# Attention with its mask and position terms added by a TensorE product, keys masked on GpSimd, value copies on ScalarE

## The chip, the cores and the metric

One NeuronCore of a Trainium2 chip runs the whole program. The metric is the time of one execution on the device in microseconds (us), as the median of several runs. The kernel is written by hand for five engines, with an explicit semaphore for every dependence: PE (TensorE), VectorE, ScalarE, GpSimd, and SP, which only issues transfers. Each engine works through its own instructions in order.

## The reference

A batch of B = 64 sequences of S = 32 tokens with D = 128 features passes through two blocks. Their order:

```python
x = x + attn0(cond(x))        # cond: pooling by a small scorer; attn0: 16 heads of 8
x = x + ffn(cond2(x))         # cond2: "context": moving averages, gates; ffn: quantized
x = x + attn1(subject(x))     # subject: x @ W[subject_id] + b; attn1: 16 heads of 8
x = x + moe(category(x))      # category: x @ W[cat_ids] + b; moe: two passes, 6 experts
```

The two attentions are what the change is about. In the first one a token looks back over a window of 128 positions in sequences of 32. So it sees itself and the tokens before it, and the empty positions of the window count with a score of 0 in the softmax and with a value of zero. The second is causal with a position term per head:

```python
# attn0, per head: scores = q.k over the window, 0 where empty, / sqrt(8); softmax; @ v; @ wo.T + bo
# attn1, per head:
scores = einsum(q, k) / sqrt(8) - slope[h] * abs(i - j)     # -inf where j > i
out = softmax(scores) @ v;  out @ Wo.T + bo
```

## The kernel before

All N = 2048 tokens stay in SBUF, features on the partitions: X (the residual), H (the input of the stage). The stages run one after the other: pooling, attention 0, context, FFN, subject product, attention 1, category product, MoE. An engine goes from one stage to the next as soon as its own list allows. "arena" in the profile is one tensor that the stages share; "small" holds scalars per partition.

**Attention** (attention_pe, attention_act, attention_pool, attention_dve, lines 371 to 574) works in PARTS = 8 parts of 256 tokens, 8 sequences each. For part j:

- project (L375, L376): PE makes q and k, 128x256 each, into one bank of PSUM (j % 2).
- expand (L450, L454): ScalarE spreads them to Q2 and K2, 128x1024 each. Q2 has four copies of q, one per group g of heads, each with scale and bias per partition; K2 has four copies of k, each with the other heads masked out by scale hmask and bias kbiases. One score matmul of 128x128 per sequence then gives all 16 heads: rows are (g, query), columns (h, key).
- scores (L397): 8 matmuls, 4 into each of two banks (score_bank); two pairs of banks alternate.
- VectorE's scores (L525, L529 to L532): it adds the bias (K["causal"] in layer 0, K["alibi"] in layer 1) while it moves PSUM to the arena tile S3, in two halves of 512, then takes the row maximum over 32 keys into smax; layer 0 also raises it to at least 0 (L530).
- GpSimd subtracts the maximum (L501), ScalarE takes exp (L465, and exp of the negative maximum in L467 for layer 0's empty positions), VectorE sums and inverts (sums: L536, L539 in layer 0, L540), GpSimd multiplies (L505), VectorE transposes 32x32 blocks (L546).
- mix (L412): 32 small matmuls with the values V3, into bank 7 for parts 0 to 5. Since it is one bank, mix of part j waits for the residual of j-1. ScalarE copies the result to OT (L472), output (L418) is the product with wo, and VectorE's residual (L551) adds it with bo to X.
- values (L382, L384): once per chunk c of 512 tokens (two parts), into bank 2. The copies to V3 (move_v, L489) are 16 of 32x128, 8 by ScalarE (half 0) and 8 by VectorE (half 1).

The order of the work is the order in each engine's function. VectorE's round j is: scores(j), sums(j-1), transpose(j-2), residual(j-3), and in odd rounds move_v. ScalarE's: exp(j), expand(j+2), OT(j-2), in even rounds move_v. PE's: project(j+2), output(j-3), scores(j+1), values, mix(j-2). GpSimd's: subtraction(j), product(j-1). In round 0 VectorE also does other stages' preparation: ctx_weights_dve and ffn_weight_steps_dve in layer 0 (L346 to L356), hot_dve in layer 1 (L1300, L1301).

**Weight loads.** SP loads 64 subject weights of 64 KB in a loop (L1704 to L1706) once the context stage has passed its "somagate" step (L1703), and 64 category weights (L1711, L1712) once PE has finished with the subject weights (L1709), each with an index read from SBUF. Both go to the tensor chosen. own_pe (the subject and category products, L1283) waits for all 64 loads before its first product:

```python
pe.wait_ge(s["hot"], 1)
...
pe.wait_ge(loaded, 16 * B)
```

## Time and profile before

| what | us |
|---|---|
| median of 3 runs | 553.83 |
| lowest, highest | 552.43, 555.88 |
| the profiled execution | 551.82 |
| its span in the profile | 550.0 |

The profile is of one execution. Its span is the time from the first to the last instruction; 1.8 us of the measured time lie around it. Every duration below is of this execution. "L501" is line 501 of the kernel. PE is TensorE's matmul, PEld its weight load, DVE VectorE, ACT ScalarE, POOL GpSimd, SPq the queue in which SP issues transfers. In a timeline a row is a run of like instructions: start, time from the first start to the last end, engine, line, operation, operands, shapes, count, and in brackets the idle time of the engine ahead of it with what ended it. In groups: busy time and mean of one in ns, then the idle time ahead of the group's instructions and what ended most of it. The waiting instruction's time begins after its wait; but an instruction that is held up for a port is shown longer.

### The profile page before, as it was taken

The page shows a single profiled execution, that of the slowest core. Times are in us where ns is not written, and L with a number is a line of the kernel's source. Part 1 is how long each engine was busy: PE and PEld are TensorE (multiplying, and loading weights), DVE is VectorE, ACT ScalarE, POOL GpSimd, SP SyncE. Part 2 cuts the span into 40 slices and gives each one's busy share as a digit, 9 for nine tenths or more (in the row PEclk, how much of TensorE's full clock was granted, in tenths as well). Part 3 has the DMA queues.
Part 4 walks back from the last instruction along what each step waited for, and adds up shares of the span by engine and source line. Part 5 has one row for each costly group of instructions (what it writes and reads, how often), then busy time and mean ns, then how long its engine had stood idle before and what let it go on. Part 6 is the DMA issues. An engine that isn't in the chain of part 4 may idle for free. (4 is left out here: it accounts for less than half of the span.)

```text
span 550.0 us, 9779 instructions
## 1 busy us (share of the span) xinstructions
PE 427.6 (78%) x3438; PEld 331.6 (60%) x3438; DVE 408.0 (74%) x772; ACT 246.8 (45%) x411; POOL 172.5 (31%) x138
## 2 busy tenths in 40 slices
PE   1477677499997596034977886699999999999993
PEld 0155566368774442033455675488888888887882
DVE  6739989876366665977828879748778778879775
ACT  1249777163122448965139868134222233224230
POOL 6642544508877100003302545440112111201011
PEclk9779687699798889555788778699999999999997
DMA  8300000000000111111102222200000000000000
GB/s 312 127 0 2 2 0 2 3 1 1 1 1 1 29 47 45 44 43 44 47 22 58 63 60 60 60 7 0 1 2 0 1 2 1 1 21 1 19 21 19
DMA packets 20635, 16.05 MB, mean 29 GB/s; under 512 B 2288, under 2 KB 19056, under 8 KB 20208
## 3 DMA queue, kind: packets, MB, share of 16 engines
q1 hardware_dynamic: 20592, 15.48, 8.8%
q8 instruction: 27, 0.44, 0.3%
q14 instruction: 16, 0.13, 0.1%
HBM read 14.42 MB, written 1.05 MB: 28 GB/s over the span
## 5 line engine op out<-in xcount | busy, mean ns | idle before, releaser
L1450 ACT ACTIVATE arena<-PS,small 128x512 f32<-128x512 f32 x64 | 44.0, 688 | 117.1 <-PE PS L1375 117.0
L1390 PE MATMUL PS<-t_moe,arena 128*128 128x128 f32 x512 | 69.9, 280 | 2.0 <-DVE arena L1558 2.0
L1390 PEld LDWEIGHTS PS<-t_moe,arena 128*128 128x128 f32 x512 | 65.3, 193 | 9.0 <-DVE arena L1558 5.0
L1558 DVE SCALAR_TENSOR_TENSOR arena<-PS,t_moe,arena 128x512 f32<-128x512 f32 x64 | 48.0, 750 | 26.7 <-issue 19.2
L501 POOL TENSOR_TENSOR arena<-arena,small 128x1024 f32<-128x1024 f32 x16 | 30.7, 1916 | 86.3 <-DVE small L532 52.2
L1578 DVE SCALAR_TENSOR_TENSOR arena<-PS,arena 128x128 f32<-128x128 f32 x192 | 53.7, 343 | 3.8 <-PE PS L1390 3.7
L1373 PE MATMUL PS<-mod_high,powers 128*128 128x512 f32 x128 | 55.9, 437 | 0.0
L397 PE MATMUL PS<-arena 128*128 128x128 f32 x256 | 39.4, 319 | 14.9 <-ACT arena L454 14.9
L1375 PE MATMUL PS<-mod_high,powers 128*128 128x512 f32 x128 | 50.9, 398 | 0.0
L1374 PE MATMUL PS<-mod_low,powers 128*128 128x512 f32 x128 | 50.4, 394 | 0.0
L397 PEld LDWEIGHTS PS<-arena 128*128 128x128 f32 x256 | 38.3, 232 | 18.7 <-ACT arena L454 14.3
L1487 POOL TENSOR_TENSOR arena<-arena 128x512 f32<-128x512 f32 x8 | 8.3, 1042 | 110.5 <-DVE arena L1588 110.5
L914 POOL TENSOR_TENSOR arena<-arena 128x960 f32<-128x960 f32 (+14 forms) x30 | 37.1, 1237 | 8.6 <-DVE arena L976 5.3
L976 DVE TENSOR_TENSOR arena<-PS,arena 128x1024 f32<-128x1024 f32 (+15 forms) x32 | 22.7, 723 | 20.5 <-PE PS L653 8.9
L505 POOL TENSOR_TENSOR arena<-arena,small 128x1024 f32<-128x1024 f32 x16 | 30.7, 1917 | 5.9 <-DVE small L540 5.9
L450 ACT ACTIVATE arena<-PS,small 128x256 f32<-128x256 f32 x64 | 30.8, 561 | 2.2 <-PE PS L376 2.0
L454 ACT ACTIVATE arena<-PS,small,t_const 128x256 f32<-128x256 f32 x64 | 31.1, 586 | 0.0
L489 DVE COPY arena<-PS 32x128 f32<-32x128 f32 x64 | 18.6, 291 | 12.9 <-PE PS L384 12.0
L1375 PEld LDWEIGHTS PS<-mod_high,powers 128*128 128x128 f32 x128 | 24.2, 189 | 5.6
L412 PE MATMUL PS<-arena 128*32 128x32 f32 x1024 | 15.0, 223 | 15.0 <-DVE X L551 11.1
L1374 PEld LDWEIGHTS PS<-mod_low,powers 128*128 128x128 f32 x128 | 24.5, 191 | 2.9
L1373 PEld LDWEIGHTS PS<-mod_high,powers 128*128 128x128 f32 x128 | 24.4, 191 | 2.8
(289 smaller groups left out, 936.2 us busy)
## 6 DMA issues: line engine op xcount, KB each, us to landing
chosen<-w_subject SPq DMA_DIRECT2D x64, 64.0 KB, 1.8
chosen<-w_category SPq DMA_DIRECT2D x64, 64.0 KB, 1.8
t_moe<-moe_w SPq DMA_DIRECT2D x1, 1625.5 KB, 13.2
X<-x_fm SPq DMA_DIRECT2D x1, 1024.0 KB, 6.3
chosen<-x_tm SPq DMA_DIRECT2D x1, 1024.0 KB, 8.3
out<-arena SPq DMA_DIRECT2D x4, 256.0 KB, 2.4
t_attn<-attn SPq DMA_DIRECT2D x2, 321.5 KB, 9.2
t_ffn<-ffn_w SPq DMA_DIRECT2D x1, 576.0 KB, 10.3
```

The source lines that it names most:

```text
L397: ins = pe.matmul(o, Q2[j % 2][:, r], K2[j % 2][:, r], start=True, stop=True)
L450: act.activation(qv(Q2[j % 2])[:, :, g, :], q, ACT.Identity, bias=qbiases[i][:, g:g + 1], scale=qscales[i][:, g:g + 1])
L454: ins = act.activation(qv(K2[j % 2])[:, :, h, :], k, ACT.Identity, bias=kbiases[i][:, h:h + 1], scale=K["hmask"][:, h:h + 1])
L501: pool.tensor_tensor(rows, rows, over(smax[j % 3], 2, S), ALU.subtract).then_inc(s["shifted"], 1)
L914: pool.tensor_tensor(o, o, PP[k % 4][:, 0:2 * BPC * valid].rearrange("p (b s) -> p b s", s=valid), ALU.add)\
L1373: pe.matmul(to, piece(high, k), xh, start=True, stop=False)
L1374: pe.matmul(to, piece(high, k), xl, start=False, stop=False)
L1375: pe.matmul(to, piece(low, k), xh, start=False, stop=True).then_inc(done, 1)
L1390: ins = pe.matmul(to[:, t * P:(t + 1) * P], HH[u % 3][:, t * P:(t + 1) * P], w, start=k >= 2 or (k == 0 and t == 0), stop=k >= 2, skip_gro ...
L1450: act.activation(SB[u % 3], bank(2 + u % 2), ACT.Silu, bias=gbias[:, k:k + 1]).then_inc(mo["s"], 1)
L1558: dve.scalar_tensor_tensor(HH[u % 3], bank(u % 2), bias, SB[u % 3], ALU.add, ALU.mult).then_inc(mo["hh"], 1)
L1578: ins = dve.scalar_tensor_tensor(ACC[:, r], bank(4 + v % 2)[:, r], WX[:, at_w:at_w + 1], base[:, r], ALU.mult, ALU.add)
```

## The change

It edits the two attentions and the constants.

- Scores: a first matmul per bank, with start, writes mask and position terms for all 512 columns; the four score matmuls then accumulate (start=False). Its operands are of type float32r (one pass), 68 rows deep: row q of mask_rows picks the query's row of 0 or -1e30, rows 32 to 35 and 64 to 67 pick the group's slopes times key position, as a high and a low part. In layer 1 the term is slope times j instead of minus slope times (i - j), which is the same in a softmax over j.
- VectorE takes the maximum straight from PSUM, both banks in one instruction, then subtracts it while moving PSUM to S3; bias addition (L525) and GpSimd's subtraction (L501) are gone. A pair of banks is free for part j+2 when its subtraction is done.
- Keys: ScalarE makes one plain copy of k with bias (KRAW, 128x256), GpSimd multiplies it with the head mask into K2 (expand_k, 128x1024). kbiases is gone.
- Values: all 16 copies of a chunk are ScalarE's, 8 in each round.
- Preparation: VectorE fills mask_rows and mask_terms in the pooling stage; the constants are 224 columns wider.

The diff, cut to its core:

```diff
-CONST = [("ident", P), ("alibi", HG * S), ("causal", S), ...
+CONST = [("ident", P), ("rows", P), ("mask0", HG * S), ("mask1", HG * S), ...
+        mask_rows = sb("mask_rows", P, f32r)
+        mask_terms = [sb(f"mask_terms{i}", HG * S, f32r) for i in range(2)]
+        KRAW = [region(PT) for _ in range(2)]
+        MASKED = 64 + G
 # pooling_dve, after blend_exp
+            dve.tensor_copy(mask_rows[:, :], K["rows"])
+            dve.tensor_copy(mask_terms[0][:, :], K["mask0"])
+            link(dve.tensor_copy(mask_terms[1][:, :], K["mask1"]))
+            low = slice(64, 64 + G)
+            dve.tensor_tensor(mask_terms[1][low, :], K["mask1"][low, :], mask_terms[1][low, :].bitcast(f32), ALU.subtract)\
+                .then_inc(a["masks"], 1)
 # attention_pe, scores(j)
-                pe.wait_ge(s["qk"], past["qk"] + j + 1)
-                for b in range(PB):
-                    if b % 4 == 0 and j >= 2:
-                        pe.wait_ge(s["biased"], past["biased"] + 2 * (j - 2) + b // 4 + 1)
...
+                if j >= 2:
+                    pe.wait_ge(s["shifted"], past["shifted"] + j - 1)
+                for n in range(2):
+                    pe.matmul(score_bank(j, n), mask_rows[0:MASKED, :], over(mask_terms[i][0:MASKED, :], 1, 4),
+                              start=True, stop=False)
+                    if n == 0:
+                        pe.wait_ge(s["qk"], past["qk"] + j + 1)
+                        pe.wait_ge(s["k"], past["k"] + j + 1)
+                    for b in range(4):
+                        r = slice((4 * n + b) * P, (4 * n + b + 1) * P)
+                        ins = pe.matmul(score_bank(j, n)[:, b * P:(b + 1) * P], Q2[j % 2][:, r], K2[j % 2][:, r],
+                                        start=False, stop=b == 3)
+                    ins.then_inc(s["s_ps"], 1)
 # attention_act, expand(j)
+                act.activation(KRAW[j % 2], bank(j % 2)[:, PT:2 * PT], ACT.Identity, bias=w["bk"]).then_inc(s["k_raw"], 1)
...
-                for h in range(HG):
-                    ins = act.activation(qv(K2[j % 2])[:, :, h, :], k, ACT.Identity, bias=kbiases[i][:, h:h + 1],
-                                         scale=K["hmask"][:, h:h + 1])
 # attention_act, the order
             expand(0)
-            move_v(act, i, 0, 0, s["v_act"])
+            move_v(act, i, 0, 0)
             expand(1)
+            move_v(act, i, 0, 1)
...
-                if j + 2 < PARTS and j % 2 == 0:
-                    move_v(act, i, j // 2 + 1, 0, s["v_act"])
+                if j + 2 < PARTS:
+                    move_v(act, i, j // 2 + 1, j % 2)
 # attention_pool
-            for j in range(PARTS + 1):
-                if j < PARTS:
-                    rows = score_rows(j)
-                    pool.wait_ge(s["maxed"], past["maxed"] + j + 1)
-                    pool.tensor_tensor(rows, rows, over(smax[j % 3], 2, S), ALU.subtract).then_inc(s["shifted"], 1)
...
+            def expand_k(j):
+                if j >= 2:
+                    pool.wait_ge(s["s_ps"], past["s_ps"] + 2 * (j - 1))
+                pool.wait_ge(s["k_raw"], past["k_raw"] + j + 1)
+                pool.tensor_tensor(qv(K2[j % 2]), over(KRAW[j % 2].rearrange("p (b s) -> p b s", b=PB), 2, HG),
+                                   over(over(K["hmask"], 1, PB), 3, S), ALU.mult).then_inc(s["k"], 1)
+            expand_k(0)
+            expand_k(1)
+            for j in range(PARTS):
+                if j + 2 < PARTS:
+                    expand_k(j + 2)
+                rows = score_rows(j)
+                pool.wait_ge(s["recip"], past["recip"] + j + 1)
+                pool.tensor_tensor(rows, rows, over(ssum[j % 3], 2, S), ALU.mult).then_inc(s["normed"], 1)
 # attention_dve, scores(j)
-                for n in range(2):
-                    dve.wait_ge(s["s_ps"], past["s_ps"] + 2 * j + n + 1)
...
-                    dve.tensor_tensor(o, p_, bias, ALU.add).then_inc(s["biased"], 1)
...
+                dve.wait_ge(s["s_ps"], past["s_ps"] + 2 * j + 2)
+                masked = bank(3 + 2 * (j % 2), 2).rearrange("p (r s) -> p r s", s=S)
+                link(dve.tensor_reduce(smax[j % 3], masked, AX.X, ALU.max))
                 if i == 0:
...
+                    link(dve.tensor_scalar(smax[j % 3], smax[j % 3], 0.0, None, ALU.max))
+                dve.tensor_tensor(score_rows(j), masked, over(smax[j % 3], 2, S), ALU.subtract).then_inc(s["shifted"], 1)
...
-            move_v(dve, i, 0, 1, s["v_dve"])
...
-                if j % 2 == 1 and j + 1 < PARTS:
-                    move_v(dve, i, j // 2 + 1, 1, s["v_dve"])
```

Beside it, project waits for KRAW's copy too (its bank holds k), values and mix wait for ScalarE's value copies alone, and attention_scales_dve loses its kbiases instruction (L509).

## Rows read from the trace of the kernel before

**Rows 1.** Busy time of each engine (instructions) in the two attention stages, PE clock, DMA

```profile
36.80:111.50 74.70, 52.83 (x734) 42.49 (x733) 64.80 (x110) 50.62 (x122) 31.71 (x17) 0.79 0.01 2
286.00:358.00 72.00, 54.10 (x733) 42.33 (x731) 57.95 (x92) 50.43 (x114) 30.36 (x16) 0.79 0.21 60
```

**Rows 2.** The same view; first attention, from the first L525 to part 7's

```profile
43.05:97.14 54.09, 40.11 (x438) 33.03 (x436) 50.89 (x85) 42.35 (x101) 24.30 (x13) 0.81 0.01 1
```

**Rows 3.** Timeline of VectorE, a round of the first attention

```profile
90.56 1.29 DVE L525 TENSOR_TENSOR arena<-PS,t_const 128x512 f32<-128x512 f32 x2
...
93.14 0.18 DVE L530 TENSOR_SCALAR small<-small 128x32 f32<-128x32 f32 x1
...
94.48 0.88 DVE L539 SCALAR_TENSOR_TENSOR small<-small,t_const 128x32 f32<-128x32 f32 x1
```

**Rows 4.** Groups of VectorE in the window 43.05 to 97.14

```profile
L525 DVE TENSOR_TENSOR arena<-PS,t_const 128x512 f32<-128x512 f32 x15 | 9.8, 685 | 0.8 <-PE PS L397 0.6
...
L489 DVE COPY arena<-PS 32x128 f32<-32x128 f32 x24 | 7.0, 291 | 0.4
...
L348 DVE TENSOR_SCALAR t_ctx<-t_ctx,small 128x128 f32<-128x128 f32 x1 | 1.7, 1729 | 0.0
```

**Rows 5.** Groups of ScalarE in the window 43.05 to 97.14

```profile
L454 ACT ACTIVATE arena<-PS,small,t_const 128x256 f32<-128x256 f32 x28 | 13.6, 585 | 0.0
...
L465 ACT ACTIVATE arena<-arena 128x1024 f32<-128x1024 f32 x7 | 7.4, 1058 | 8.3 <-POOL arena L501 8.3
L489 ACT ACTIVATE arena<-PS 32x128 f32<-32x128 f32 x27 | 7.2, 267 | 2.7 <-PE PS L384 2.4
L472 ACT ACTIVATE arena<-PS 128x256 f32<-128x256 f32 x4 | 1.7, 420 | 0.0
```

**Rows 6.** Lines L1711 and L1712: ns min/median/max, first and last start us

```profile
L1711 SPq TENSOR_LOAD <-t_int x64: 264/268/281, 284.9 to 355.9; - x64
...
L1712 SPq DMA_DIRECT2D chosen<-w_category x64: 345/345/715, 285.7 to 356.6; - x64
```

**Rows 7.** Timeline of PE, the subject and the category product's first run

```profile
278.28 3.40 PE L1283 MATMUL PS<-chosen,X 128*32 128x128 f32 x64 [2.74 <-DMA chosen<-w_subject]
...
358.41 1.96 PE L1283 MATMUL PS<-chosen,X 128*32 128x128 f32 x64 [0.55 <-DMA chosen<-w_category]
```

**Rows 8.** Groups by shape over the whole span

```profile
L1481 POOL TENSOR_TENSOR mod_low<-arena,mod_high 128x512 fp32r<-128x512 f32 x4 | 5.1, 1287 | 0.3
L982 DVE TENSOR_TENSOR arena<-PS,chosen 128x1024 f32<-128x1024 f32 x4 | 4.9, 1215 | 0.0
```

**Rows 9.** Timeline of VectorE in the pooling stage

```profile
4.33 4.04 DVE L281 TENSOR_SCALAR t_cond<-t_cond,small 128x128 f32<-128x128 f32 x1
...
10.80 0.29 DVE L300 TENSOR_SCALAR t_cond<-t_cond,small 128x128 f32<-128x128 f32 x1
...
20.56 0.68 DVE L327 TENSOR_TENSOR arena<-PS,arena 32x512 f32<-32x512 f32 x1 [2.26 <-PE PS L222]
```

**Rows 10.** Timeline of GpSimd in the first attention

```profile
46.25 1.92 POOL L501 TENSOR_TENSOR arena<-arena,small 128x1024 f32<-128x1024 f32 x1 [8.40 <-DVE small L530]
...
93.41 1.91 POOL L501 TENSOR_TENSOR arena<-arena,small 128x1024 f32<-128x1024 f32 x1 [4.80 <-DVE small L530]
```

**Rows 11.** Timeline of PE at the MoE stage's start

```profile
365.00 0.40 PE L1374 MATMUL PS<-mod_low,powers 128*128 128x512 f32 x1
365.23 0.39 PE L1375 MATMUL PS<-mod_high,powers 128*128 128x512 f32 x1
```

**Rows 12.** Groups of PE in the window 36.8 to 111.9

```profile
L397 PE MATMUL PS<-arena 128*128 128x128 f32 x128 | 20.0, 322 | 8.3 <-ACT arena L454 8.3
L412 PE MATMUL PS<-arena 128*32 128x32 f32 x512 | 7.4, 220 | 9.1 <-DVE X L551 7.0 <-DVE arena L546 2.0
```

**Rows 13.** Busy times as in rows 1, at the two products' starts; third last, PE clock

```profile
278.28:281.60 3.32, 3.32 (x64) 2.90 (x64) 0.00 (x0) 0.60 (x1) 0.00 (x0) 0.55 0.02 5
358.40:361.70 3.30, 3.29 (x100) 2.91 (x100) 0.69 (x1) 1.20 (x2) 0.00 (x0) 1.00 0.02 5
```

69 lines of the change are left out of this document (24 added, 45 removed).

## The prediction

> **What bounds the kernel now.** I read the busy times of the stages first. The two attention stages take 74.7 us (36.8 to 111.5) and 72.0 us (286 to 358), and all that the change touches lies in them and in some 1 us of preparation [rows 1]. In the first one VectorE is busy 64.8 of 74.7 us; PE has 52.8, ScalarE 50.6, GpSimd 31.7.
>
> Next I cut that stage by its own cadence, from the first bias addition (43.05) to that of part 7 (97.14): in these 54.09 us VectorE is busy 50.89, that is 94% [rows 2]. The reader is to see in VectorE's timeline of a part that it goes from one instruction to the next without a gap [rows 3], and in its groups what it does [rows 4]. So in this stretch VectorE sets the pace. ScalarE is busy 42.35 of the 54.09 us; of its 11.7 us of idle time 8.3 are spent on GpSimd's subtraction L501 and 2.7 on the values product [rows 5].
>
> The second attention stage is different at its end. SP loads 64 category weights one after the other, reading its first index at 284.9 and its last at 355.9 [rows 6]: 71.0 / 63 = 1.127 us each, at SP's own rate. It starts when PE has finished with the subject weights, so before the stage begins, and own_pe waits for all 64. The last DMA is issued at 356.6, and PE starts the first L1283 at 358.41 after a wait of 0.55 us for it [rows 6, 7]. The loads are already what the end of this stage waits for.
>
> **The change part by part, first attention stage.** Off VectorE in the middle stretch: 14 bias additions of 0.685 us (the fifteenth of the group lies on its edge), 9.6; 24 value copies, 7.0 [rows 4]. On it: 7 subtractions of 1024 elements from PSUM. L982 is such an operation, a 1024-element TENSOR_TENSOR with one operand in PSUM, 1.215 us [rows 8]: 8.5; the upper bound is two bias additions, 1.37 (9.6), the lower L982's own (8.5). The maximum now reads PSUM; I leave it as it is, since the bias additions read PSUM at the rate of the others. L348 took 1.73 us for 128x128 where the like-sized L300 took 0.29 [rows 4, 9]: it ran beside GpSimd's L501 of 46.25 to 48.17 [rows 10], which is gone from there: 1.4 off. Sum: 50.9 - 9.6 - 7.0 + 8.5 - 1.4 = 41.4 us.
>
> ScalarE in that stretch: 28 masked key copies go, 13.6; 7 plain copies KRAW of 128x256 come, each like L472, 0.42: 2.9. It gets VectorE's half of the values, 4 times 8 copies at 0.267: 8.5 [rows 5]. Sum: 42.4 - 13.6 + 2.9 + 8.5 = 40.2.
>
> GpSimd: the subtraction (1.92 us) gives way to the product of KRAW with the head mask, also 128x1024 with broadcast operands. I take 1.92, as L501 [rows 10], which is the lower bound too; the upper one is 2 x 1.287 = 2.57, from L1481, which has two full operands [rows 8]. It runs beside ScalarE's four query copies, so keys and queries are ready some 2.4 us after the projection instead of 3.9. Behind the product in GpSimd's queue stands the normalisation of part j, and VectorE's transpose waits for that.
>
> PE: 2 mask products of 512 columns per part in the one-pass format. The MoE stage's L1374 and L1375 start 0.23 us apart, at the full clock [rows 11]: 0.46 per part, or 0.92 at half the clock, 3.2 to 6.4 in 7 parts. The first of the two comes ahead of the wait for the keys and is covered by it, as PE waits 8.3 us before L397 in this stage [rows 12]; the second lies in the way. The banks are now held until the subtraction ends, not the bias addition; there are two pairs, so the next user is a whole part behind, and I cost this at nothing; if that cover is gone, it is one subtraction, 1.2 us, a part.
>
> So VectorE has 41.4 us and ScalarE 40.2 where 50.9 and 42.4 stood. If VectorE alone set the pace at 94%, the stretch would be 44.0, 10 us less: the upper end. Two engines of equal load that wait for each other in order don't reach it. ScalarE: 40.2 busy, 2.7 for the values as now, and about half of the 8.3 that it waits for the subtraction, which takes 0.7 us less (1.22 against 1.92) and needs no handover: 40.2 + 2.7 + 4.2 = 47.1, 7 less than 54.1. The 6.25 us ahead of the stretch and the 14.8 behind I leave as they are. **First attention: -7 us.** Bounds: -10 (above), and -2 (ScalarE keeps all 11.7 of idle time, 51.9).
>
> **Preparation.** Three copies of 128x128 (0.29 each, as L300) and a small TENSOR_TENSOR come, two small instructions go: some 0.6 us net on VectorE, which later waits 2.26 us for PE before L327: hidden [rows 9]. The constants grow by 224 columns, 0.11 MB; VectorE's L281 stands behind a GpSimd memset until 8.37 in any case [rows 9]: hidden. If both covers were gone, 1 us.
>
> **Second attention: no gain, +1.4 us.** By the same sums its arithmetic would end some 7 us earlier. But PE waits for the 64 loads, and they start with the stage: its beginning moves with the rest of the kernel, its end stays where the loads end. New is an idle time of some 7 us on PE before L1283. In the subject stage PE had waited there 2.74 us, its first 64 matmuls took 3.40 us, and the granted clock from 278.28 to 281.6 was 0.55 in the mean, so nearly all of it at 1.2 GHz; in the category stage, after a wait of 0.55 us, they took 1.96 us at 1.00, 2.4 GHz [rows 7, 13]. The difference, 1.44 us, comes on the path; bounds 0 and 1.44. The wait of 2.74 us in the subject stage is for loads that start at a fixed step of the context stage, so all that moves rigidly.
>
> **Sum:** -7.0 + 1.4 = -5.6 us. The profiled execution took 551.82 us, span 550.0: 546.2. The median of the runs before, 553.83, is 2.0 above it; at its level the prediction is 553.8 - 5.6 = **548.2 us**. A measurement of this kernel can tell about 1%, 5.5 us, from no change; the forecast lies just there.
>
> **The rivals.** (a) VectorE keeps the pace alone: -10 + 1.4 = -8.6, 545.2; or 543.8 if PE isn't slow afterwards. For: its 94%. Against: ScalarE has 40.2 us for a stretch of 44, with 2.7 of known waits.
> (b) A chain keeps the pace that the change hardly shortens: the mix of part j waits for residual j-1, as they share a bank, ScalarE's output copy waits for the mix, and its value copies stand behind that. Gain 0 to 3, taken as 1.5: 553.7. For: PE waits 7.0 us for L551 before L412 [rows 12]. Against: the gapless VectorE of rows 3.
> (c) Slower: GpSimd's product holds VectorE up. L539, for 32 columns, takes 0.88 us from 94.48 to 95.36; GpSimd's L501 ran from 93.41 to 95.32 [rows 3, 10]. So L539 waits for GpSimd's end, as L348 did. The relu step L530 is a TENSOR_SCALAR like L348. Today it takes 0.18 [rows 3] while GpSimd stands still, waiting for it; afterwards a product can run beside it. Price: half a product per part before L530, 0.3 more before L539. At 2.57 us per product that is 1.6 us per part, 12.8 in 8 parts, less the 5.7 that VectorE has to spare (47.1 - 41.4): 7.1 lost, so -7 + 7.1 + 1.4 = +1.5, 555.3. It decides from 1.4 us per part on. At 1.92 and nothing more for L539 it is 0.96 x 8 = 7.7, less 5.7: 2 of the 7 are lost.
> The Trainium skill's page SBUF — State Buffer (section Who interferes with whom) says that a fast-mode TENSOR_SCALAR takes both port pairs, and that an instruction with two SBUF inputs needs the pair shared with GpSimd, which GpSimd keeps for a whole instruction. By that rule (c) works in some measure, and the sum would be 550.2 with the short product. The trace agrees for L348 and L539 and has no L530 beside GpSimd.
> (d) The second stage's gain passes through, another 7 and no slow clock: 553.8 - 14 = 539.8. Only if the loads got quicker; no row says so.
>
> **Chances.** Forecast (first attention -5 to -9) 0.50, its own range 546.2 to 550.2; (a) 0.15; (b) 0.20; (c) 0.12; (d) 0.03. Faster by over 1% (under 548.3): half of the forecast, (a) and (d): 0.43. Slower by over 1% (over 559.4): the far end of (c), with holds beyond its price: 0.08. Within 1%: 0.49. The range goes from (a) without the slow clock, 543.8, to just over (c), 556.
>
> **What would show it.** Right: the first attention stage lasts 66 to 70 us instead of 75, VectorE is busy about 53 in it, SP's loads still take 1.13 us each, and PE waits some 7 us for them before the category L1283, whose first 64 take 3.4 us. Wrong: a first stage of 73 us or more, with L530 at about 1 us (then c) or at 0.18 (then b); a product far from 1.92; no longer wait for the category loads.

## Result, and the profile after

| what | before | after |
|---|---|---|
| median of 4 runs each, taken together | 554.77 | 546.23 |
| lowest, highest | 552.43, 555.88 | 544.47, 548.25 |
| the profiled execution, and its span | 551.82, 550.0 | 546.99, 545.1 |

The ratio is 0.9876, with a 95% interval of 0.9841 to 0.991: 1.2% faster by the ratio; the two medians lie 8.5 us apart, 1.5%. (Ratios are taken over the runs within 1.5% of the fastest of the same kernel; two runs of e1, one of e5 and three of e12 below lie above that and count in the median only.) The two profiled executions lie closer together, 4.9 us by span: the one of before, 551.82, is 3 us under its median, the one of after 0.8 above its own. What follows compares the profiles, so it has 4.9 us to account for, and not 8.5.

The windows view of after, cut at the same places as the stages of before: start, first attention, context and FFN stages, subject product, second attention, category product, MoE. Columns are window, its length, busy time and count of PE, PEld, DVE, ACT and POOL, then PE's granted clock, DMA share and GB/s.

```profile
0.00:38.68 38.68, 16.53 (x50) 8.98 (x50) 22.69 (x50) 7.03 (x12) 24.76 (x32) 0.82 0.41 159
38.68:106.28 67.60, 51.01 (x751) 41.17 (x750) 53.85 (x71) 48.31 (x130) 31.04 (x17) 0.85 0.01 2
106.28:272.66 166.38, 116.62 (x553) 76.70 (x551) 113.42 (x139) 79.79 (x82) 56.45 (x42) 0.82 0.09 26
272.66:280.61 7.95, 7.82 (x144) 6.30 (x145) 1.97 (x3) 2.39 (x4) 0.00 (x0) 0.79 0.01 2
280.61:341.53 60.92, 47.97 (x748) 38.27 (x746) 45.82 (x52) 47.52 (x121) 30.69 (x16) 0.92 0.21 60
341.53:361.96 20.43, 8.82 (x146) 6.91 (x145) 3.02 (x6) 2.62 (x5) 0.35 (x2) 0.66 0.12 35
361.96:545.10 183.14, 172.49 (x1091) 148.36 (x1089) 143.65 (x378) 53.77 (x74) 29.54 (x30) 0.98 0.02 7
```

The first and the last of these windows in the kernel before, in the same columns (the attention stages are in [rows 1]; cut as here, they are 75.0 and 71.9 us long):

```profile
0.00:36.91 36.91, 15.12 (x49) 8.42 (x50) 22.80 (x48) 7.03 (x12) 24.18 (x32) 0.82 0.43 163
...
364.69:550.00 185.31, 173.95 (x1091) 149.71 (x1088) 143.74 (x378) 53.80 (x74) 29.55 (x30) 0.97 0.02 7
```

The reader is to see three things. The first attention stage went from 75.0 to 67.6 us. The second went from 71.9 to 60.9, but what follows it, up to the MoE stage, went from 6.7 (358.00 to 364.69) to 20.4, and that takes it all back and 2.8 more. And the ends of the kernel, which the change does not touch, moved by themselves: the first attention starts 1.8 later, the MoE stage is 2.2 shorter. The sum over the stages: +1.8 - 7.4 + 0 + 0.1 - 11.0 + 13.7 - 2.2 = -4.9 (with unrounded numbers).

The first attention from the first part's row maximum to part 7's, the stretch that answers to [rows 2] (54.09 us, VectorE 50.89, ScalarE 42.35 busy):

```profile
45.01:91.59 46.58, 35.81 (x444) 29.49 (x442) 42.51 (x54) 39.64 (x108) 23.93 (x13) 0.93 0.01 2
```

Groups of VectorE, ScalarE, PE and GpSimd over the stage of after (answers to [rows 4, 5, 12]):

```profile
L536 DVE TENSOR_TENSOR arena<-PS,small 128x1024 f32<-128x1024 f32 x8 | 9.8, 1225 | 0.3
L533 DVE TENSOR_REDUCE small<-PS 128x32 f32<-128x1024 f32 x8 | 9.7, 1210 | 15.6 <-PE PS L411 15.6
...
L535 DVE TENSOR_SCALAR small<-small 128x32 f32<-128x32 f32 x8 | 6.2, 769 | 0.3
...
L499 ACT ACTIVATE arena<-PS 32x128 f32<-32x128 f32 x64 | 17.2, 268 | 4.2 <-PE PS L394 3.5
L477 ACT ACTIVATE arena<-arena 128x1024 f32<-128x1024 f32 x8 | 8.5, 1057 | 1.5 <-DVE arena L536 1.3
L462 ACT ACTIVATE arena<-PS,t_attn 128x256 f32<-128x256 f32 x8 | 3.8, 474 | 0.5 <-PE PS L387 0.3
...
L404 PE MATMUL PS<-mask_terms,mask_rows 68*128 68x512 f32 x16 | 8.8, 552 | 0.0
...
L511 POOL TENSOR_TENSOR arena<-arena,t_const 128x1024 f32<-128x1024 f32 x8 | 15.4, 1924 | 8.4 <-ACT arena L462 8.4
```

So the new subtraction takes 1.225 us, the key product on GpSimd 1.924, the plain key copy 0.474, and the relu step (0.18 in [rows 3]) now has a mean of 0.769. Of L533's 15.6 us of waiting, 12.6 are the stage's beginning. ScalarE's exp, L477, which in the middle stretch of before waited 8.3 us for GpSimd's subtraction, waits 1.5 us in the whole stage. Next, rows of VectorE's timeline, one round's start and a later step, and behind them GpSimd's of the same time (answers to [rows 3, 10]):

```profile
77.64 1.21 DVE L533 TENSOR_REDUCE small<-PS 128x32 f32<-128x1024 f32 x1
78.88 1.29 DVE L535 TENSOR_SCALAR small<-small 128x32 f32<-128x32 f32 x1
80.20 1.23 DVE L536 TENSOR_TENSOR arena<-PS,small 128x1024 f32<-128x1024 f32 x1
...
92.84 0.18 DVE L535 TENSOR_SCALAR small<-small 128x32 f32<-128x32 f32 x1
```

```profile
78.20 1.93 POOL L511 TENSOR_TENSOR arena<-arena,t_const 128x1024 f32<-128x1024 f32 x1
...
90.28 1.91 POOL L521 TENSOR_TENSOR arena<-arena,small 128x1024 f32<-128x1024 f32 x1 [3.18 <-DVE small L544]
```

GpSimd's key product runs from 78.20 to 80.13, and L535, which begins at 78.88, ends at 80.17. At 92.84 GpSimd has no product under way, and L535 takes 0.18. That is the hold of rival (c), in its mild form.

The end of the second attention in PE's timeline (answers to [rows 7]), and SP's reads of the category indices (answers to [rows 6]):

```profile
339.53 1.49 PE L431 MATMUL PS<-arena,t_attn 128*128 128x256 f32 x3
340.95 0.69 PE L1273 MATMUL PS<-arena,t_moe 32*128 32x64 f32 x2
353.12 3.64 PE L1284 MATMUL PS<-chosen,X 128*32 128x128 f32 x64 [11.48 <-DMA chosen<-w_category]
356.69 1.12 PE L1290 MATMUL PS<-t_const,arena 128*128 128x128 f32 x4
357.73 1.50 PE L1284 MATMUL PS<-chosen,X 128*32 128x128 f32 x32
```

```profile
L1712 SPq TENSOR_LOAD <-t_int x64: 263/268/278, 279.5 to 350.7; - x64
```

The loads still come every (350.7 - 279.5) / 63 = 1.130 us. The attention stage is 11 us shorter, and PE waits 11.48 us instead of 0.55. Behind that wait the first 64 products take 3.64 us instead of 1.96.

### The profile page after: what moved, and what is told of

It reads as the page before. It is cut to its first block and busy times, and to the rows that moved or that the text cites. A ratio compares the mean times of both kernels' runs of the same rounds, so it can differ in the third digit from the quotient of the medians.

```text
span 545.1 us, 9780 instructions
## 1 busy us (share of the span) xinstructions
PE 421.3 (77%) x3470; PEld 326.7 (60%) x3470; DVE 384.4 (71%) x694; ACT 241.4 (44%) x427; POOL 172.8 (32%) x138
## 5 line engine op out<-in xcount | busy, mean ns | idle before, releaser
L411 PE MATMUL PS<-arena 128*128 128x128 f32 x256 | 36.0, 286 | 9.2 <-POOL arena L511 9.2
L511 POOL TENSOR_TENSOR arena<-arena,t_const 128x1024 f32<-128x1024 f32 x16 | 30.8, 1925 | 37.9 <-ACT arena L462 37.9
L411 PEld LDWEIGHTS PS<-arena 128*128 128x128 f32 x256 | 34.9, 200 | 13.0 <-ACT arena L465 7.5
L521 POOL TENSOR_TENSOR arena<-arena,small 128x1024 f32<-128x1024 f32 x16 | 30.6, 1915 | 34.4 <-DVE small L544 34.4
L533 DVE TENSOR_REDUCE small<-PS 128x32 f32<-128x1024 f32 x16 | 19.5, 1218 | 26.9 <-PE PS L411 26.8
L499 ACT ACTIVATE arena<-PS 32x128 f32<-32x128 f32 x128 | 34.3, 268 | 5.1 <-PE PS L394 3.5
```

The source lines that it names most:

```text
L411: ins = pe.matmul(score_bank(j, n)[:, b * P:(b + 1) * P], Q2[j % 2][:, r], K2[j % 2][:, r], start=False, stop=b == 3)
L499: ins = act.activation(dst[32 * g:32 * g + 32, :, q, :, g, :], v[32 * q:32 * q + 32, :, g, :, :], ACT.Copy)
L511: pool.tensor_tensor(qv(K2[j % 2]), over(KRAW[j % 2].rearrange("p (b s) -> p b s", b=PB), 2, HG), over(over(K["hmask"], 1, PB), 3, S), ALU ...
```

## The experiments

In all of them the kernel before ran on the same chip (medians of 555.4, 555.8, 555.3 and 553.0 us in the four sets of runs). The stage lengths are of one profile each; what they are good for is weighed at e12.

**e1, the relu step by another instruction.** The row maximum is written beside a zero, and a TENSOR_REDUCE over the pairs takes the place of the TENSOR_SCALAR:

```diff
-link(dve.tensor_scalar(smax[j % 3], smax[j % 3], 0.0, None, ALU.max))
+link(dve.tensor_reduce(smax[j % 3], pairs[j % 3].rearrange("p (r t) -> p r t", t=2), AX.X, ALU.max))
```

> The kernel after, with one edit in attention 0: the row maximum is raised to 0 by a TENSOR_REDUCE over pairs (maximum, 0) and no longer by a TENSOR_SCALAR. Computes the same. In the kernel after, L535 (the TENSOR_SCALAR, 128x32) took 0.77 us in the mean, 0.18 when GpSimd stood still, 1.29 at most. Theory A (the TENSOR_SCALAR waits for GpSimd's product, and VectorE is close to setting the pace): the new step takes about 0.2 us in every part; VectorE's busy time in the first attention stage falls from 53.9 to about 49.5 us, and the stage, 67.6 us, gets shorter by 2 to 4.5 us. Theory B (the wait is real but VectorE has slack, PE and ScalarE set the pace): the step takes 0.2 us, the stage shrinks by less than 1 us. Theory C (the long times are not a wait for GpSimd, but come from the chained wait behind the reduction): the new step takes 0.7 to 0.8 us as well and nothing moves. The total follows the stage one for one.

Measured: 546.54 us, ratio 0.983 (0.9773 to 0.9886). The step takes 0.220 us:

```profile
L536 DVE TENSOR_REDUCE small<-PS 128x32 f32<-128x1024 f32 x8 | 9.8, 1222 | 17.6 <-PE PS L413 17.6
...
L538 DVE TENSOR_REDUCE small<-small 128x32 f32<-128x64 f32 x8 | 1.8, 220 | 0.3
```

VectorE is busy 49.85 us in the stage instead of 53.85, and the stage takes 66.66 instead of 67.6. Of the 4.0 us freed, 0.9 show, and 2.0 reappear as waiting for the scores of PE (17.6 instead of 15.6). That is theory B by the stage's length. But PE's granted clock in the stage was lower too, 0.82 for 0.85, and the totals, 546.54 and 546.23 us, can't tell an effect of this size from nothing: what the hold costs the stage is known only to be small.

**e2, keys back on ScalarE** (the masked copies of the kernel before; mask product, subtraction on VectorE and values on ScalarE stay):

```diff
-act.activation(KRAW[j % 2], bank(j % 2)[:, PT:2 * PT], ACT.Identity, bias=w["bk"]).then_inc(s["k_raw"], 1)
+for h in range(HG):
+    ins = act.activation(qv(K2[j % 2])[:, :, h, :], k, ACT.Identity, bias=kbiases[i][:, h:h + 1],
+                         scale=K["hmask"][:, h:h + 1])
```

> The kernel after, with the keys part undone: ScalarE makes the four masked copies of the keys again (kbiases is back), GpSimd only normalises, KRAW is gone. Theory A (two engines of equal load: the key product relieves ScalarE by some 1.5 us a part, and this is part of the gain): ScalarE is busy 48.3 + 8 x 1.48 = 60 us in the first attention stage and sets its pace; the stage becomes 70 to 73 us instead of 67.6 although L535 drops to 0.18. Theory B (the product on GpSimd costs as much by its hold on VectorE as it saves ScalarE): the stage stays within 1 us of 67.6. In the second attention stage nothing is seen of it in the total: its arithmetic ends later than after 60.9 us, but PE still waits for the 64 category loads, whose rate stays 1.13 us.

Measured: 553.04 us, ratio 0.9978 (0.995 to 1.0005). By the ratio the whole gain is gone, and the stage, 75.0, lies above the 70 to 73 of theory A. The two attention stages' windows, and VectorE's largest idle time in the first:

```profile
38.10:113.06 74.96, 55.63 (x753) 44.43 (x752) 49.58 (x71) 59.66 (x154) 15.85 (x9) 0.82 0.01 2
287.10:362.26 75.16, 55.63 (x756) 44.89 (x758) 45.99 (x52) 59.21 (x146) 15.33 (x8) 0.84 0.20 58
```

```profile
L524 DVE TENSOR_REDUCE small<-PS 128x32 f32<-128x1024 f32 x8 | 9.8, 1225 | 27.4 <-PE PS L409 27.4
```

VectorE has even less to do than in the kernel after, 49.6 us, and the stage takes 75.0: it waits 27.4 us for scores, while ScalarE is busy 59.7 (it keeps the value copies of the change, so it has 8.8 us more than in the kernel before). In the second stage too the 75.2 us are longer than the loads need, and PE has no wait for them.

**e3, half of the value copies back on VectorE**, all else as in the kernel after:

```diff
-    ins = act.activation(dst[...], v[...], ACT.Copy)
+    ins = eng.activation(o, n, ACT.Copy) if half == 0 else eng.tensor_copy(o, n)
```

> The kernel after, with the values part undone: VectorE makes 8 of the 16 value copies of a chunk again. Theory A (VectorE sets the pace or nearly does): VectorE gets 32 copies, 9.3 us, ScalarE loses 8.5; the first attention stage grows from 67.6 by 3 to 6 us. Theory B (ScalarE sets the pace): the stage shrinks by 1 to 4 us. Theory C (both have slack beside a chain over PE): within 1 us. The total follows the first attention stage only; the second one ends with the category loads in any case.

Measured: 551.92 us, ratio 0.9958 (0.9936 to 0.9981), as theory A had the stage.

```profile
37.60:109.36 71.76, 52.37 (x752) 42.65 (x751) 62.78 (x103) 39.54 (x98) 31.28 (x17) 0.83 0.01 2
```

VectorE 62.8 busy, ScalarE only 39.5, and the stage is 4.2 us longer than after: here VectorE's list is the long one.

**e5, the mask product alone.** e2 and e3 together: of the change only the product of mask and position terms and the subtraction on VectorE are left.

```diff
-                if j + 2 < PARTS:
-                    expand_k(j + 2)
...
+                if j % 2 == 1 and j + 1 < PARTS:
+                    move_v(dve, i, j // 2 + 1, 1, s["v_dve"])
```

> The kernel after with the keys part and the values part both undone: what is left of the change is the mask product on PE and the maximum and subtraction on VectorE straight from PSUM. ScalarE then has the load of the kernel before (some 51 us in the first attention stage), VectorE some 58.5 (65.2 less 16 bias additions, 11.0, less 1.4 for L348 and some 3 of L539's waits, plus 8 subtractions, 9.8) . Theory A (the slower of the two engines, with about 14 us of fill, tail and waits, sets the stage): 70 to 73 us against 75.0 before, since the reduction of VectorE's work shows only in part. Theory B (as e2, where ScalarE's 60 us made 75.0: the key copies on ScalarE sit in the chain projection, keys, scores, and no relief of VectorE helps while they do): 74 us or more, total ratio to before 0.995 or higher.

Measured: 552.57 us, ratio 0.9938 (0.9918 to 0.9959).

```profile
36.60:110.96 74.36, 56.86 (x753) 45.94 (x752) 58.90 (x103) 50.71 (x122) 16.35 (x9) 0.79 0.01 2
288.30:359.16 70.86, 52.34 (x748) 41.94 (x746) 54.95 (x84) 50.04 (x113) 15.32 (x8) 0.86 0.21 59
```

VectorE's and PE's rows that wait most, in the first stage:

```profile
L526 DVE TENSOR_REDUCE small<-PS 128x32 f32<-128x1024 f32 x8 | 9.8, 1224 | 7.4 <-PE PS L410 7.4
...
L410 PE MATMUL PS<-arena 128*128 128x128 f32 x128 | 21.7, 325 | 5.5 <-ACT arena L468 5.5
```

This is the run that speaks against "VectorE sets the pace" as the whole account: 6.3 us of VectorE's work are gone from the first stage (65.2 to 58.9), and the stage is 0.6 shorter. VectorE now waits 7.4 us for scores, and PE, ahead of the scores, 5.5 us for ScalarE's masked key copies, L468. By the stage's length that is theory B; the ratio of the totals, with 0.9918 to 0.9959, lies near B's bound of 0.995.

The totals say something more. By the medians e5 is 3.3 us faster than the kernel before, clear of noise, and not 0.6. Its profiled execution, 555.23, is one of its longer ones, 2.7 over its median, and that of before is a quick one; the stages between the attentions, which the edit doesn't touch, take 3 us more in it. Of the 3.3 us the profile shows 0.6 in the first attention and 1.0 in the second; where the rest lies, no trace shows.

**e6, the keys alone on GpSimd**, put into the kernel before:

```diff
+pool.tensor_tensor(qv(K2[j % 2]), over(KRAW[j % 2].rearrange("p (b s) -> p b s", b=PB), 2, HG),
+                   over(over(K["hmask"], 1, PB), 3, S), ALU.mult).then_inc(s["k"], 1)
```

> The kernel before with the keys part alone: KRAW by ScalarE, product with the head mask by GpSimd, which keeps its subtraction too, so it has three operations of 1.92 us a part. Theory A (VectorE sets the pace of the kernel before, 94% busy in the middle stretch): relief of ScalarE gives little, the first attention stage stays at 73 to 76 us, and more of VectorE's small steps wait for GpSimd. Theory B (the key copies on ScalarE are the step that counts, as e2 says): the stage falls to 68 to 71 us without the mask product. GpSimd is busy about 46 us in the stage by either.

Measured: 556.03 us, ratio 1.0007 (0.9984 to 1.003).

```profile
37.60:112.76 75.16, 52.02 (x736) 41.16 (x735) 67.34 (x111) 39.16 (x98) 46.49 (x25) 0.77 0.01 2
```

```profile
L536 DVE TENSOR_TENSOR arena<-PS,t_const 128x512 f32<-128x512 f32 x16 | 10.3, 683 | 0.2
...
L541 DVE TENSOR_SCALAR small<-small 128x32 f32<-128x32 f32 x8 | 3.9, 482 | 0.3
```

ScalarE has 11.7 us less to do (50.9 to 39.2) and nothing is gained, as theory A had it: VectorE keeps its list, 2.1 us longer than before, with the relu step at 0.482 us beside GpSimd's operations, which now are three a part (GpSimd is busy 46.5 us). VectorE hardly ever waits for scores, 0.2 us ahead of L536, so neither GpSimd's longer list nor PE is what holds this stage.

**The table of the first stage**, from these runs. The middle stretch is, as in [rows 2], from the first part's bias addition or maximum to part 7's; behind its length stands the share of it in which VectorE and ScalarE are busy. Times are in us.

| kernel | VectorE | ScalarE | stage | PE clock | middle stretch | ratio of totals |
|---|---|---|---|---|---|---|
| before | 65.2 | 50.9 | 75.0 | 0.80 | 54.1: 94%, 78% | 1 |
| e6, keys only | 67.3 | 39.2 | 75.2 | 0.77 | 54.8: 97%, 57% | 1.0007 |
| e5, mask product only | 58.9 | 50.7 | 74.4 | 0.79 | 52.5: 86%, 78% | 0.9938 |
| e2, mask product and values | 49.6 | 59.7 | 75.0 | 0.82 | 53.2: 72%, 94% | 0.9978 |
| e3, mask product and keys, half of the values | 62.8 | 39.5 | 71.8 | 0.83 | 51.3: 96%, 60% | 0.9958 |
| after | 53.9 | 48.3 | 67.6 | 0.85 | 46.6: 91%, 85% | 0.9876 |
| e1, after with the other relu step | 49.9 | 48.3 | 66.7 | 0.82 | 45.6: 84%, 87% | 0.983 |

How good are such stage lengths? The attention code of the kernel after ran in five more profiles (e4, e7, e8, e9, e10), with first stages of 67.6 to 68.9 us, that of before in one more (e11), with 74.9. Differences over 2 us in the table are beyond that spread, smaller ones are not; e12 shows one case that lies further off.

The two parts of the change that take work off one engine alone give 0.6 (mask product) and -0.2 us (keys) in this stage. Together they give 3.2, with the values 7.4. It is not one engine's list. Where VectorE's list is left long (before, e6, e3) it is busy 94 to 97% of the stretch; where ScalarE's is (e2), ScalarE is at 94%; in e5 neither is, and VectorE waits for scores whose keys ScalarE makes. A part goes through projection, ScalarE's copies, scores and VectorE's maximum, and both engines do other parts' work between, so either side alone holds the stage near 75.

In the second attention the parts weigh otherwise: 71.9 us before, 67.8 with the keys alone (e6), 70.9 with the mask product alone (e5), 75.2 in e2, 62.0 in e3, 60.9 after. VectorE's list is shorter there, 57.9 us before, and the keys alone bring 4.1. None of these gains reaches the total: PE then waits for the category loads, 5.30 us in e6, 2.16 in e5 and 10.63 in e3.

**e4, mask constants loaded and prepared late.** They get a tensor of their own, loaded behind the first attention's weights, and VectorE rounds them after its other preparation:

```diff
-(t_attn[0], attn0, l_attn0), (t_ctx, ctx_w, l_ctx),
+(t_attn[0], attn0, l_attn0), (t_masks, masks, l_masks), (t_ctx, ctx_w, l_ctx),
```

> The kernel after, with the three new mask constants in a tensor of their own, loaded behind X and the first attention's weights, and with the four preparing VectorE instructions moved behind attention_scales, into the wait for the scorer's matmuls. Computes the same. In the kernel after, the first attention began at 38.68 us against 36.91 before: the preparation was not hidden. Theory A (the 0.11 MB delay X and x_tok, so that PE's first scorer matmul starts 0.4 us late and then the clock rises a step later: 5.35 us became 6.25): here it starts at 36.9 to 37.3 and the total falls by 1.4 to 1.8 us. Theory B (the shift is VectorE's work ahead of the mask building): the same fall, but with the scorer matmuls still starting at 12.0. Theory C (chance of the clock's phase from run to run): the start stays at 38 or more.

Measured: 548.03 us, ratio 0.9893 (0.9859 to 0.9926). The first attention starts at 38.4 us, no earlier than in the kernel after (38.7), as theory C had it. Over the profiles of this study that have the early preparation, it starts between 36.6 and 38.7; in the three without it (before, e6, e11) at 36.9, 37.6 and 36.8. So the 1.8 us are within what one profile differs from the next, and nothing here puts them down to the early transfer or its preparation.

**e7 and e11, 16 of the 64 category loads left out**, in the kernel after and in the one before. The 16 rows' own weights are missing in the product, and what lies in their places is used.

```diff
-            for b in range(B):
+            for b in range(48):
```

> The kernel after, but with only the first 48 of the 64 category weights loaded, and own_pe waiting for 48: the last 16 sequences use what stands in their place. It leaves out a quarter of the loads and nothing of the arithmetic. Theory A (the second attention's gain is capped by SP's loads): PE's first category matmul no longer waits 11.5 us; 16 loads of 1.127 us are 18.0 us, more than the wait, so the attention's own end is next, and the total falls by 11.5 us and by the slow clock's share, 1 to 2.5 us more: 12 to 14 us under the kernel after, 532 to 535. Theory B (the weights' wait covers something else that ends at the same time, such as the clock or the stage's own end): less than 4 us.

Measured: 533.76 us, ratio 0.9602 (0.9568 to 0.9636). The two stages are unchanged (67.6 and 60.9), and PE goes straight on, at the full clock (a granted 1.00 from 341 us on):

```profile
340.88 0.47 PE L1273 MATMUL PS<-arena,t_moe 32*128 32x64 f32 x2
341.28 1.96 PE L1284 MATMUL PS<-chosen,X 128*32 128x128 f32 x64
```

Against the kernel after that is 12.5 us less: the 11.5 of the wait and part of the slow products behind it. That is theory A. The gain of the second attention stage is real, and the loads take all of it.

> The kernel before, with 16 of the 64 category loads left out, and with them these rows' own category weights (what lies in those places is used instead); all else as it was. Control for the same edit to the kernel after, which took 12.5 us. Theory A: in the kernel before, the second attention stage and the loads ended within 0.55 us of each other, so less than 1 us comes off, ratio 0.995 to 1.0. Theory B: the loads hold back more than that wait (they share queues and memory with the arithmetic), so the stage of 71.9 us gets shorter too: ratio 0.985 or lower.

Measured: 551.29 us, ratio 0.9938 (0.9911 to 0.9965). By the ratio that lies between the two theories; the medians are 4.0 us apart. In its profile the second stage takes 70.46 us instead of 71.9, with no wait behind it. The 0.6% are more than the 0.55 us of wait in the profile of before. That profile is of one run; that the loads were the later ones in more of the runs of before would explain it, but no trace shows it. Either way the same edit brings the kernel after 12.5 us and the kernel before 4.

**e8, the wait taken chunk by chunk.** Four semaphores, and PE waits for the 16 weights of a chunk ahead of that chunk's products:

```diff
-            pe.wait_ge(loaded, 16 * B)
+            if s is l1:
+                pe.wait_ge(loaded, 16 * B)
...
+                    if s is l2:
+                        pe.wait_ge(loaded[c], 16 * CB)
```

> The kernel after, with own_pe of the category stage waiting for the 16 weights of its chunk, one semaphore per chunk, and not for all 64 (the subject stage as it was). Computes the same. Theory A (the loads cap the stage, and the arithmetic behind them costs 8.8 us from the first category matmul to the MoE's first, after 353.1): three of four chunks are done under the loads, behind the last load come 64 matmuls, four transposes and the additions of one chunk, 2.5 to 4 us, so the total falls by 4.5 to 6.5 us against the kernel after. Theory B (the MoE stage depends on the first chunk only and gains nothing, since PE works in order): less than 1 us. The end of SP's loads stays put by both.

Measured: 545.36 us, ratio 0.9805 (0.9773 to 0.9837).

```profile
351.95 1.94 PE L1287 MATMUL PS<-chosen,X 128*32 128x128 f32 x32 [7.97 <-DMA chosen<-w_category]
...
355.44 0.78 PE L1377 MATMUL PS<-mod_high,powers 128*128 128x512 f32 x1
```

The MoE stage begins 3.5 us behind the last wait, instead of 8.84. But from there to the end it takes 186.8 us instead of 183.1, with its first products at 0.78 and 0.58 us where PE's timeline of after has 0.48 and 0.39. That fits a slow time of PE which the products between the wait and the MoE stage no longer take up; how long it lasted was not measured. By the profiles 2.9 us of span are gained, but the first attention also starts 1.8 us earlier in this one. From the end of the second attention on it is 5.1 us less up to the MoE stage and 3.6 more in it. By the medians, 0.9 us apart, it can't be told from nothing: the 4.5 to 6.5 us of theory A did not come.

**e9, SP reads four indices, then issues four loads:**

```diff
-            for b in range(B):
-                i = sp.value_load(IN["category"][0:1, b:b + 1], min_val=0, max_val=NCAT - 1)
+            for b0 in range(0, B, 4):
+                picks = [sp.value_load(IN["category"][0:1, b:b + 1], ...) for b in range(b0, b0 + 4)]
+                for b, i in zip(range(b0, b0 + 4), picks):
```

> The kernel after, with the 64 category loads issued in groups of four: SP reads four indices and then issues their four loads; the same loads, in the same order, into the same places. Theory A: what a load costs SP (1.130 us) is mostly the pause for reading its index, so the reads of a group overlap; a load falls to 0.9 us or less, the last one is issued at 338 us or earlier instead of 351.8, PE's wait of 11.48 us for the category loads is gone, and up to 11 us come off the total: 533 to 540 us, about 0.97. Theory B: SP works each read and each issue off one after the other, and the step stays at 1.10 to 1.15 us a load: the wait stays at about 11 us and the total at 545 to 548, ratio 0.985 to 0.99.

Measured: 547.94 us, ratio 0.9886 (0.984 to 0.9931). The issue of the loads, with its first and last start:

```profile
L1714 SPq DMA_DIRECT2D chosen<-w_category x64: 345/346/1258, 281.9 to 351.6; - x64
```

(351.6 - 281.9) / 63 = 1.106 us each, and PE waits 10.51 us. Theory B: reading ahead hides next to nothing.

**e10, the subject loads written out** instead of in a loop:

```diff
-            with sp.Fori(0, B) as b:
-                i = sp.value_load(IN["subject"][0:1, bass.ds(b, 1)], min_val=0, max_val=NSUB - 1)
+            for b in range(B):
+                i = sp.value_load(IN["subject"][0:1, b:b + 1], min_val=0, max_val=NSUB - 1)
```

> The kernel after, with SP's loop over the 64 subject loads written out, as the category loads are. In the kernel after, the loop gives a load every 1.49 us (176.2 to 270.1), and PE waits 3.67 us for the last one ahead of the first subject matmul. Theory A: written out, a load costs SP 1.13 us as in the category stage, the loads end 23 us earlier, the 3.67 us are gone, and since the category loads start behind the subject stage, they and PE's wait for them move along: total lower by 3 to 5 us, with the first 64 subject matmuls at 2.0 us instead of 3.1, ratio about 0.98. Theory B: the wait was one of several that end together (the sums for the own weights, the one-hot product), and under 1 us comes off: ratio 0.985 to 0.99.

Measured: 541.25 us, ratio 0.9773 (0.9733 to 0.9813). SP's loads and PE's timeline at the two products:

```profile
L1707 SPq DMA_DIRECT2D chosen<-w_subject x64: 332/333/356, 176.5 to 246.4; - x64
```

```profile
268.47 1.95 PE L1284 MATMUL PS<-chosen,X 128*32 128x128 f32 x64
...
346.27 3.64 PE L1284 MATMUL PS<-chosen,X 128*32 128x128 f32 x64 [7.85 <-DMA chosen<-w_category]
```

The subject loads end 24 us earlier, at 1.11 us each instead of 1.49. The wait of 3.67 us is gone, the products run at once at the full clock, the category loads start earlier and so does everything behind them: 5 us by the medians, the upper end of theory A. Here a wait ahead of the start of a paced queue was paid in full. The wait of 2.74 us in [rows 7] was such a one, and the forecast treated it as given.

**e12, together:** e1, e8 and e10, and each category load is released as soon as PE has used the subject weights in its place:

```diff
-            sp.wait_ge(l1["ps"], TILES + 1)
             for b in range(B):
+                if b % 4 == 0:
+                    sp.wait_ge(l1["ps"], b // 4 + 2)
```

> The kernel after with four edits together: the subject loads written out, each category load released as soon as PE has used the subject weights in its place (one wait per four loads, instead of one for all 64 ahead of the first), the wait for category weights taken chunk by chunk, and the relu step by TENSOR_REDUCE. Alone, written-out loads gave 538.0 us of span, chunk waits 542.2, against 545.1. Theory A: the category loads now start at about 269 us instead of 279.5, the last of them lands at 343 or so, some 4 us behind the end of the second attention stage (about 337) instead of 11.5, and with the chunk waits only the last 32 products stand behind it: the product stage is 3 to 5 us behind the last load. Together 9 to 13 us off the kernel after: 533 to 538 us, ratio 0.960 to 0.970. Theory B: the gains overlap, since all of them take away the same wait, and the slow clock of PE in the stage behind gives part back: not more than 2 us better than written-out loads alone, 539 to 541 us, ratio 0.972 to 0.977.

Measured: 534.36 us (527.23 to 537.34), ratio 0.9569 (0.95 to 0.9639): 12 us less than the kernel after by the medians, and the fastest here that leaves nothing out. Its runs scatter more than any other kernel's: three lie at 527.2 to 532.3 and three at 536.5 to 537.3, and the ratio is of the first three. The median is inside theory A's 533 to 538, the ratio a little under its 0.960. The profile is of the fastest run, 527.23. The share of each of the four edits was not measured apart from e1, e8 and e10; the early release of the loads ran only here. Its two attention stages, and PE's timeline at the category product:

```profile
36.70:98.26 61.56, 47.13 (x752) 37.95 (x751) 49.68 (x71) 48.22 (x130) 31.85 (x17) 0.94 0.01 2
268.90:336.06 67.16, 53.57 (x756) 42.94 (x758) 45.88 (x52) 47.82 (x122) 30.67 (x16) 0.85 0.21 60
```

```profile
335.51 0.46 PE L1278 MATMUL PS<-arena,t_moe 32*128 32x64 f32 x2
335.90 1.96 PE L1292 MATMUL PS<-chosen,X 128*32 128x128 f32 x64
```

No wait for the loads is left: SP issues the first of them at 263.8 us, 5 us ahead of the second attention, and the last at 335.0. And the stages show what one profile of a stage is good for. The first attention's code is that of e1, with 66.66 us there at a granted clock of 0.82, and 61.56 here at 0.94. VectorE's and ScalarE's busy times are the same within 0.2 us, only PE's differ, 52.7 and 47.1. The second attention's code is that of the kernel after: 60.9 at 0.92 there, 67.16 at 0.85 here, and 60.9 to 63.8 in the other six profiles of it. So the same code can differ by 5 to 6 us in a stage, with PE's clock, from one profile to the next.

## Why the prediction held, and where it didn't

By its time it held: 548.2 was forecast at the level of the median, 546.2 measured, inside the range and inside the forecast's own range of 546.2 to 550.2 by its lower edge. By the time alone rival (a), 545.2, lies nearer; the stages decide between them, -7.4 us in the first attention against (a)'s -10. Against the profile, 546.2 was forecast and 547.0 measured. The gain forecast, 5.6 us, stands against 4.9 in the profiles and 8.5 in the medians. Step by step:

- **Terms of the first stage: right in size, two of them by luck.** ScalarE's 40.2 us in the middle stretch came out at 39.64, the stretch at 46.58 for 47.1, the product at 1.924 for 1.92, the subtraction at 1.225 for 1.215; ahead of the stretch and behind it stand 6.33 and 14.69 us for 6.25 and 14.8. VectorE's 41.4 came out at 42.51, but two terms that the sum lacks nearly cancel in it: the relu step, 4.7 us more in 8 parts, and L539, which no longer runs into GpSimd's subtraction and fell from 0.805 to 0.253 us in the mean, 4.4 less. And the stretch's 47.1 holds "about half of the 8.3" that ScalarE waited for the subtraction. That half, 4.2, was a guess, and it isn't what happened: in the stretch exp waits 0.2 us. ScalarE's idle time is 6.94 us nonetheless, for 6.9 in the sum, since it waits 4.1 for the values, 1.2 for the mix, and the rest in small pieces.
- **The mask product** is at the dear end: in PE's timeline the scores start 0.42 and 0.32 us behind the two mask products of a part (81.70 to 82.12, 82.93 to 83.25) at the full clock, 0.74 a part, where 0.46 was taken (and 0.92 at half the clock).
- **"In this stretch VectorE sets the pace": this step is half of the account.** It holds as far as e6 goes: with ScalarE relieved alone, VectorE stays at 97% and the stage at 75. What it lacks is the second holder right behind. A list busy 94% of the time, going from one instruction to the next without a gap, doesn't say how far it is ahead of the next one: e5 took 6.3 us off it for 0.6, and e2 with 49.6 us of VectorE work stayed at 75.0. The other holder is ScalarE, through the way of the keys to the scores, and only relieving both let the stage go. The number -7 came out right because the sum for the new stretch was made over ScalarE's busy time and waits, and not over VectorE. Read by VectorE alone, the mask product on its own would have been given several us; it got 0.6 in this stage and 3.3 in the medians of the total.
- **Rival (a)** fell by the stretch, 46.58 us against its 44.0, with VectorE at 91%. **Rival (b)**, a gain of 0 to 3 us, fell by the stage, 67.6 us; its chain is still there, as PE waits 7.6 us for the residual ahead of the mix, for 7.0 before. **Rival (d)** fell by the wait of 11.48 us.
- **Rival (c), the hold on VectorE: its mechanism is there, its size was taken too high.** The relu step rose by 0.59 us in the mean, 4.7 in 8 parts, where half a product, 0.96, was taken, 7.7 in all. Against the 5.7 us to spare of its own sum, 4.7 leave nothing lost instead of 2. Taking the hold away (e1) brought 0.9 us of stage at a somewhat lower clock, less than two profiles can tell, and nothing that the totals can tell. The rule of the Trainium skill that the prediction weighed (SBUF — State Buffer, section Who interferes with whom) is borne out (L535 ends with L511, at 80.17 and 80.13). The rule says that an instruction of VectorE which needs the port pair it shares with GpSimd waits for GpSimd's whole instruction when GpSimd's was issued first.
- **Second attention: right in its place, short in both sizes.** The loads capped it, at 1.130 us each for 1.127 forecast, and e7 shows it by the other side. But the stage's arithmetic became 11 us shorter, not 7, so the wait was 11.48 for "some 7", and the slow clock behind it cost 2.56 us (6.28 to 8.84 from the first product to the MoE stage) for 1.44. The forecast's 1.44 counted the first 64 products; the transposes behind them and the next products are slow too (1.12 for 0.66, 1.50 for 1.08). The 7 was taken over from the first stage; e6 shows what differs, as the keys alone bring 4.1 us here and nothing there. Part of the 11 goes with the clock, 0.79 before and 0.92 after; at 0.85 (e12) the same code took 67.16, 4.7 less than before.
- **"The rest moves rigidly": not quite.** Start +1.8, MoE stage -2.2. They nearly cancel, which is luck. The start varies as much between profiles of kernels that are alike up to there (36.6 to 38.7, see e4); beyond that neither was pinned down. The MoE stage had the clock at 0.98 for 0.97 and PE 1.5 us less busy.
- **Open:** why the medians differ by 8.5 us and the profiles by 4.9. The profile of before is of a quick run; how its other runs were longer, no trace shows.

## What to carry to other kernels

An engine without gaps is one holder of a stage, and another may be nearly as long: before crediting work taken off it, walk the other chain (here keys on ScalarE, then scores) with its busy time and waits, and expect single parts of a balanced change to be worth less alone than together. A queue that works at a fixed step, as SP with a load every 1.13 us, caps the stage beside it from its own start: a gain inside the stage turned into a wait here (e7 shows the other side), and one ahead of the queue's start was kept (e10). So look first at when that queue can start (release by tile, which ran only together with other edits, in e12) and how it is written (loop or straight, e10).

## What the hardware showed that was not expected

- PE's granted clock differs between profiles of the same code, and the stage's length with it: 66.66 us at 0.82 (e1) and 61.56 at 0.94 (e12). In the kernel after, PE idles from 56.07 to 59.66 us in the first stage, and the clock falls from 1.00 (2.4 GHz) to 0.50 (1.2 GHz) in that gap. It comes back between 65 and 66 us, with PE at work all the time since 59.66:

```profile
57.00:58.00 1.00, 0.00 (x0) 0.00 (x0) 0.97 (x2) 0.97 (x3) 1.00 (x2) 1.00 0.00 0
58.00:59.00 1.00, 0.00 (x0) 0.00 (x0) 1.00 (x2) 0.96 (x4) 1.00 (x1) 0.63 0.00 0
60.00:65.00 5.00, 5.00 (x82) 4.62 (x82) 2.82 (x5) 3.71 (x9) 3.80 (x2) 0.50 0.00 0
```

```profile
59.66 2.05 PE L411 MATMUL PS<-arena 128*128 128x128 f32 x8 [3.59 <-POOL arena L511]
```

In this case, then, the wait (for GpSimd's key product) came first and the clock fell in it. In e12 the same wait was 2.97 us and the clock stayed at 1.00, up to the stage's last part. What makes the one profile wait longer than the other, these runs don't tell.

- SP's loads cost nearly the same whether the indices are read one at a time or four ahead (1.130 and 1.106 us), but a loop around them costs 0.38 us each (1.49 against 1.11).
- The first 64 products take 3.64 us at a clock of 0.50 and 1.96 at 1.00. They took 3.64 behind waits of 11.48 (after), 10.51 (e9) and 7.85 us (e10), but also behind 5.30 (e6) and 2.16 (e5); they took 1.96 behind 0.55 us (before) and behind no wait (e7). The wait is not the whole story: in e5 the clock stood at 0.50 already ahead of it, from the end of the attention stage.
